# Dealing attention's eight PSUM banks as two score slots, two output banks and two side banks, with scores and values issued in halves

### What is the reference?

```python
q = rms_norm(proj(Wq), qn_w)
k = rms_norm(proj(Wk), kn_w)
v = proj(Wv)
scores = jnp.einsum('bhnd,bhmd->bhnm', q, k) * scale
attn = jax.nn.softmax(scores, axis=-1)
out = jnp.einsum('bhnm,bhmd->bhnd', attn, v)
...
x = x + 0.5 * _L0_ffn_ref(_layernorm(x, axis=-1), ...)
x = x + _L0_attn_ref(_layernorm(x, axis=-1), ...)
x = x + 0.5 * _L0_ffn_ref(_layernorm(x, axis=-1), ...)
```

### What does the change do?

The ring of scores goes from three units to two (banks 0 to 3). The output alternates between banks 6 and 5 by block, so that the wait of a block's first values is on the copy of the block before the last. The fills alternate between banks 7 and 4. In every step the four score matmuls are issued as two and two, and the four value matmuls of two steps before as two and two between them: scores 0 and 1, values 0 and 1, a wait for the exponential of the slot, scores 2 and 3, values 2 and 3. The number of matmuls and their shapes stay.

```diff
-RING = 3
+RING = 2
+OUTPUT = (6, 5)
+SIDE = (7, 4)
...
-FAST = Plan(fast_plan(), lambda i, kind, n: 6 + i % 2 if kind in ("turn_a4", "wo2") and n >= NB - 4 else 7, PREFIX)
+def side(i, kind, n):
+
+    if kind in ("turn_a4", "wo2") and n >= NB - 4:
+        return 6 + i % 2
+    return 7 if (kind, n) == ("turn_o", NB - 1) else SIDE[i % 2]
+
+
+FAST = Plan(fast_plan(), side, PREFIX)
...
-                dve.tensor_copy(oT[:, K % 2, :], bank[6]).then_inc(ot_full, 1)
+                dve.tensor_copy(oT[:, K % 2, :], bank[OUTPUT[K % 2]]).then_inc(ot_full, 1)
...
-            dve.memset(bank[6], 0.0)
+            for i in OUTPUT:
+                dve.memset(bank[i], 0.0)
...
-            def scores(K, c):
+            def scores(K, c, between):
...
                 for j in range(4):
+                    if j == 2 and s:
+                        between()
+                        pe.wait_ge(exp_done, 2 * s)
                     rows = slice(j * KROWS, (j + 1) * KROWS)
                     to = 2 * ((2 * s + j // 2) % RING) + j % 2
...
-            def values(K, c):
+            def values(K, c, parts=range(4)):
...
-                if c == 0 and K:
-                    pe.wait_ge(ot_full, K)
+                if c == 0 and K >= 2 and 0 in parts:
+                    pe.wait_ge(ot_full, K - 1)
                 pe.wait_ge(exp_done, 16 * K + 2 * c + 2)
-                for j in range(4):
+                for j in parts:
                     u = 2 * c + j // 2
-                    mm = pe.matmul(bank[6][32 * j:32 * j + VW, :], V[:, b % 2, c, 4 * g + j, :],
+                    mm = pe.matmul(bank[OUTPUT[K % 2]][32 * j:32 * j + VW, :], V[:, b % 2, c, 4 * g + j, :],
                                    probs[:, u % PSLOTS, j % 2 * 512:(j % 2 + 1) * 512],
                                    start=(c == 0), stop=(c == BT - 1))
-                mm.then_inc(pv_done, 1)
+                if 3 in parts:
+                    mm.then_inc(pv_done, 1)
...
-                        scores(K, c)
                         s = BT * K + c - LAG
-                        if s >= 0:
-                            values(s // BT, s % BT)
+
+                        def some(parts):
+                            if s >= 0:
+                                values(s // BT, s % BT, parts)
+
+                        scores(K, c, lambda: some(range(2)))
+                        some(range(2, 4))
                         fills(pl, pl.blocks[K + 1], c)
...
+                pe.wait_ge(aux_read, max(pl.emptied[key] for key in pl.event if pl.bank[key] == SIDE[1]))
                 fills(pl, pl.blocks[NB + 1])
```

### What did one profiled run look like?

How to read it: one execution, slowest core, us unless ns; L and a number is a source line. 1 busy time by engine, 2 the same in 40 slices (tenths; PEclk the granted TensorE clock), 3 DMA queues, 4 the chain that set the end, 5 groups by cost and what they waited for, 6 DMA issues and landing times.

```text
span 902.1 us, 16518 instructions
## 1 busy us (share of the span) xinstructions
PE 789.3 (87%) x5457; PEld 420.3 (47%) x5457; DVE 464.4 (51%) x1749; ACT 751.2 (83%) x1028; POOL 334.7 (37%) x403
## 2 busy tenths in 40 slices
PE   4599999999689888999898989998789789999993
PEld 3478788887212222222222212322113168888882
DVE  7876422678565565326555454344433466522355
ACT  3348788865699989999999999999999847888882
POOL 2777777647301110002100111000760525775443
PEclk9999999999899999999999999999999979999997
DMA  8633433430110000000000000032111112432543
GB/s 240 150 81 93 130 87 87 118 91 12 49 48 1 1 2 1 1 1 1 1 1 1 1 1 1 1 120 68 51 45 25 37 36 63 127 98 78 159 127 99
DMA packets 65097, 52.77 MB, mean 58 GB/s; under 512 B 7846, under 2 KB 58839, under 8 KB 65008
## 3 DMA queue, kind: packets, MB, share of 16 engines
q1 hardware_dynamic: 55920, 34.73, 14.2%
q0 software_dynamic: 9088, 16.94, 5.8%
HBM read 29.56 MB, written 23.90 MB: 59 GB/s over the span
## 4 chain that ended last, share of the span: by engine, by line
PE 47%; ACT 26%; issue 12%; DVE 10%; POOL 2%; DMA 2%; SPq 1%; ACTq 0%; POOLq 0%; DVEq 0%
ACT arena L1418 25%; PE psum L1499 12%; PE psum L1514 12%; PE psum L1614 7%; PE psum L1600 3%; PE psum L1533 3%; PE psum L1576 2%; PE psum L1478 2%; POOL sorted_x L808 2%; PE psum L1487 2%; PE psum L1544 1%; PE psum L1571 1%; DMA xs<-sorted_x 1%; PE psum L1539 1%; DVE prod L1310 0%
## 5 line engine op out<-in xcount | busy, mean ns | idle before, releaser
L1418 ACT ACTIVATE arena<-psum 128x1024 f32<-128x1024 f32 x512 | 473.5, 1129 | 19.9 <-PE psum L1600 19.6
L1614 PE MATMUL psum<-arena,V 128*16 128x512 f32 x2048 | 270.8, 601 | 5.7 <-DVE oT L1090 5.1
L808 POOL DMA_INDIRECT sorted_x<-XN,dest x128 | 124.0, 969 | 145.8 <-DVE dest L969 108.3
L1391 ACT ACTIVATE arena<-psum,arena 128x256 f32<-128x256 f32 x312 | 138.1, 474 | 27.9 <-PE psum L1499 27.5
L1499 PE MATMUL psum<-arena 128*128 128x256 f32 x624 | 150.1, 384 | 1.3 <-DVE arena L1058 0.6
L1514 PE MATMUL psum<-arena 128*128 128x256 f32 x624 | 148.5, 381 | 0.0
L1600 PE MATMUL psum<-weights 32*128 32x512 f16 x1024 | 101.2, 386 | 50.0 <-ACT arena L1418 44.0
L816 POOL DMA_INDIRECT chosen_y<-own,y_at x108 | 105.8, 979 | 75.0 <-DVE own L1065 49.8
L1499 PEld LDWEIGHTS psum<-arena 128*128 128x128 f32 x624 | 113.6, 192 | 16.1 <-issue 2.5
L1514 PEld LDWEIGHTS psum<-arena 128*128 128x128 f32 x624 | 113.2, 191 | 13.0
L1600 PEld LDWEIGHTS psum<-weights 32*128 32x128 f16 x1024 | 25.9, 91 | 192.6 <-ACT arena L1418 168.3
(11 more groups left out here) (176 smaller groups left out, 761.2 us busy)
## 6 DMA issues: line engine op xcount, KB each, us to landing
xs<-sorted_x SPq DMA_DIRECT2D x78, 130.0 KB, 2.2
weights<-in_L_ffn_W_dram SPq DMA_DIRECT2D x2, 2048.0 KB, 9.1
weights<-in_L_ffn_W_dram SPq DMA_DIRECT2D x16, 256.0 KB, 6.8
weights<-chosen_y SPq DMA_DIRECT2D x4, 1024.0 KB, 5.6
sorted_x<-zeros SPq DMA_DIRECT2D x23, 130.0 KB, 3.1
X<-in_L_attn_x_dram SPq DMA_DIRECT2D x8, 256.0 KB, 4.5
sorted_x<-XN,dest POOLq DMA_INDIRECT x128, 2.4
weights<-chosen_y SPq DMA_DIRECT2D x1, 2048.0 KB, 8.5
```

The costliest lines, as they stand in the source:

```text
L808: pool.indirect_dma_start(xs_dram, bass.IndirectOffsetOnAxis(ap=dest[:, k, i:i + 1], axis=0), XN[:, i, :], None).then_inc(scattered[G.g], 16)
L1391: act.activation(hid[:, N % 2, c, :], bank[c][:, 0:ST], ACT.Relu, bias=wbuf[:, N % 2, B1_AT + c:B1_AT + c + 1]).then_inc(relu_done, 1)
L1418: act.activation(probs[:, u % PSLOTS, :], psum[:, at:at + 2, :].rearrange("p b n -> p (b n)"), ACT.Exp, scale=UNSCALE).then_inc(exp_done, 1)
L1614: mm = pe.matmul(bank[6][32 * j:32 * j + VW, :], V[:, b % 2, c, 4 * g + j, :], probs[:, u % PSLOTS, j % 2 * 512:(j % 2 + 1) * 512], start= ...
```

### How long did it take before?

| | us |
|---|---|
| median of three runs | 905.53 |
| the profiled execution's own time | 903.94 |
| its span in the profile | 902.1 |
| attention, first to last exponential's start | 229.3 to 716.2 |
| exponentials on ScalarE (L1418), 512 of them | 473.5 busy |
| ScalarE idle just before them, released by scores | 19.6 |
| VectorE's copies of the output bank (L1090), 32 of them | 22.1 busy |

### Faster or slower?

The kernel now needs 28.2% more time.

| | before | after |
|---|---|---|
| median, us | 905.25 (4 runs) | 1159.91 (1159.2 to 1161.01, 4 runs) |
| profiled execution's own time, us | 903.94 | 1161.01 |
| its span, us | 902.1 | 1159.2 |
| first to last score matmul's start, us | 228.9 to 714.8 | 230.2 to 972.8 |

The ratio is 1.2818, with a 95% interval of 1.2798 to 1.2838. The kernel is 254.7 us slower. The attention, from its first to its last score matmul, went from 485.9 to 742.6 us, that is 256.7 us more: the whole loss is there. The granted clock of the whole run is 0.989 (0.983 before), so the clock has no part in it.

What follows compares the result with a forecast made beforehand. TensorE was to become the bound: 256 steps of 2.56 us plus 65 us of other work make attention 720 us instead of 487, 233 us more, and the kernel about 1140 us, range 1075 to 1180.

Steps and rivals of the forecast that it cites:

- half a group of matmuls side by side streams as long as a whole group: Attention, TensorE: each half needs its full streaming time, so a step costs 2.56 us instead of 1.34.
- That the halves can't overlap across kinds: Attention, TensorE: score strips cross value strips, so scores and values run in turn, about 0.33 + 0.95 = 1.28 us.
- The step that came out too small: Attention, TensorE's work besides scores and values: about 0.895 x 486 - 269 - 101 = 65 us.
- The gain held possible there: Attention, ScalarE: at most the 19.6 us it idles before exponentials, waiting for scores, can be won.
- The gain of the second output bank: Attention, TensorE: the second output bank shortens a wait that cost 5.1 us in all.
- The way to the other side: Attention: value and score halves overlap, a half costs half, ScalarE stays the bound; near 890 us, chance of faster 0.06.

### Why was the prediction right?

**What was forecast.** 1140 us (1075 to 1180) against 1159.91 measured: TensorE becomes the bound, because half a group of matmuls side by side streams as long as a whole group. The forecast of the loss, 234.5 us, is 8% below the measured 254.7.

**The main cause, shown.** The four value matmuls of a step run side by side on four 32-column strips of the array, and the four score matmuls on four 32-row strips. The change cuts each group in two and puts the other kind between. Two score matmuls still last 0.39 us as four did, half the value instructions 1.04 us for 1.05, and TensorE's busy time on values went from 268.8 to 525.4 us and on scores from 100.8 to 197.8 us, with the mean of one instruction unchanged (601 and 598 ns, 386 and 386 ns). The halves alone, in the old banks with the ring of three, took 1169.25 us; the change with its values put back whole took 942.3 us, against 904.74 for the kernel before beside them. The Trainium skill, "TensorE: Matmul & The Clock Gate", section "Measured speedup vs the span model", states that packed matmuls take together the time of one and about 4 ns for each further one; the trace agrees for the scores, with 386 ns for one, 0.39 us for two and for four, and starts 3 to 4 ns apart.

**That the halves can't overlap across kinds** was argued from starts in the timeline before (values 0.36 us after scores, the next matmul 0.98 us after values), and held: a half of scores and values took 1.29 us, forecast as 1.28. That this is so close is in part luck. The forecast took 0.33 us for the scores and 0.95 for the values, and gave no reason for going below what it had read (the 0.36 us was that of a block's first values, which wait for the copy of the output bank; one step on it was 0.32); the passes after were 0.31 and 0.98 us, one below and one above its terms. When the two halves of values were moved next to each other, with their separate issue kept, they took 1.05 us together and the kernel 944.52 us. So the loss is in alternating, not in issuing by twos. Why the alternating costs this is open. At least two explanations fit all these runs and weren't told apart: score strips cross value strips on the array, or the array empties whenever the shape of its strips changes. The two kinds differ in element type too (float16 and float32), and no run changed that. The Trainium skill, "TensorEngine Tiling (Array Packing)", section "Key Properties", states the second ("Mode switching requires drain"); the trace shows values starting 0.31 us after scores of 0.39 us, so the next kind starts just before the modelled end of the former and never beside it, which fits either explanation.

**The step that came out too small** is the term for TensorE's other work. It was put at 65 us, the engine's busy time less the busy times of the two groups. Those overlap at their edges (each half starts some 0.07 us before the modelled end of the one before), so the difference took too much off. After, attention took 742.6 us and 512 halves of 1.29 us are 660.5, which leaves 82 us for it; the start times in the trace after, from each run of other matmuls to the next scores, add up to 82.7 us. The 0.01 us more in each of the 512 halves add another 5 us: 17 + 5 = 22, and 720 + 22 is the 742 measured.

**ScalarE's side.** The gain held possible there, its 19.6 us of idle time, never had a chance: its idle time before exponentials rose to 224.7 us. The gain of the second output bank was read as 5.1 us from TensorE's waits before. With the halves in the old banks the kernel took 1169.25 us, with the new banks 1159.91, about 9 us less; the trace with the old banks has 9.0 us of that wait and the trace with the new ones none. The gain is real, and small beside the loss.

**The way to the other side**, halves overlapping so that a half costs half and the kernel ends near 890 us, is ruled out for this order by the timeline after.

**What the prediction left aside.** It did not say what two score slots cost by themselves. With the new banks (two score slots, two output banks, two side banks) and no halves the kernel took 1050.21 us: TensorE and ScalarE take turns, 1.94 us of exponentials and 0.49 us of waiting a step. Score halves cure most of that at a price of a second pass of about 0.32 us, and with values whole the kernel stood at 942.3 us, still behind the ring of three with everything whole (904.74 us). So the deal with two slots lost to the kernel before with and without score halves.

### What carries over to other kernels?

Here, matmuls that share the array as strips were one unit of time: keep all strips of a group next to each other in program order, with no matmul of another shape between. If a group has to be cut, let its halves meet those of the neighbouring step; for the value halves that came within 2 us of whole groups here (944.52 and 942.3 us). Before splitting such a group, count the alternations between shapes in a step, price each at a full pass from the timeline (start to start), and compare with the engine that bounds the stage.

### What did the runs show that was not expected?

The same 512 exponentials kept ScalarE busy 473.5 us before and 524.0 us after. With the new banks and no halves, where they stand in pairs, two took 1.94 us though one lasts 1.02 us, so the second starts 0.92 us after the first; in the kernel after, where ScalarE waits before almost each, that overlap of about 0.1 us is lost. The Trainium skill, "ScalarE: Activation LUTs", section "What ACT_TABLE_LOAD costs", says that ACTIVATEs back to back overlap by about 93 ns; the trace of those pairs agrees, with 1.02 + 1.02 - 1.94 = 0.10 us. In the kernel before, in long rows, an exponential is recorded longer, 1.12 us at the median, and starts 0.90 us after the last, an overlap of about 0.2 us. An engine that has begun to starve therefore shows more busy time for the same work: its 69.50 of 100 us after would by estimate be about 63 at the former pace (69.50 x 473.5 / 524.0).
